# Values and block work of an attention double step as matmuls on row halves

**Trace summary.** One profiled execution on the slowest core, in us unless ns is written; L12 is line 12 of the kernel. 1 busy time (PEld: TensorE's weight loads), 2 busy tenths in 40 slices (PEclk: granted clock), 3 DMA queues, 4 the chain that ended last, 5 costly groups with the idle time before them and its releaser, 6 DMA issues.

```text
span 3021.7 us, 44762 instructions; the slowest of 8 cores (3010.0 to 3021.7 us)
## 1 busy us (share of the span) xinstructions
PE 2917.7 (97%) x14656; PEld 1159.5 (38%) x14656; DVE 1064.1 (35%) x1340; ACT 2214.0 (73%) x2237; POOL 714.2 (24%) x917
## 2 busy tenths in 40 slices
PE   6999999999999999999999999999999999999987
PEld 2444333333333333333333333333333333333333
DVE  2432333243225332442234322532243223432342
ACT  3313777888888888888888888888888888888611
POOL 0000000131232222331223123312223122312354
PEclk9999999999999999999999999999999999999999
DMA  9726876423563356434663356334633455245437
GB/s 282 249 89 157 152 145 129 150 98 130 159 214 129 129 182 195 172 122 126 201 199 105 134 183 217 126 130 157 223 130 127 138 197 188 105 143 194 156 98 230
DMA packets 119180, 482.71 MB, mean 160 GB/s; under 512 B 18096, under 2 KB 37680, under 8 KB 99120
## 3 DMA queue, kind: packets, MB, share of 16 engines
q0 software_dynamic: 67600, 240.21, 28.2%
q1 hardware_dynamic: 51360, 239.64, 22.8%
HBM read 453.60 MB, written 61.87 MB: 171 GB/s over the span
## 4 chain that ended last, share of the span: by engine, by line
PE 88%; issue 3%; ACT 3%; DMA 2%; DVE 2%; SPq 1%; POOL 1%; DVEq 0%; ACTq 0%; POOLq 0%
PE ps_od L325 31%; PE ps_s L304 18%; PE pf L382 14%; PE pf L401 14%; PE pf L285 3%; PE pf L351 3%; PE ps_s L234 3%; ACT es_sb L458 3%; PE pf L249 1%; PE ps_od L249 1%; SPq L733 1%; DMA xst<-xt 1%; DMA xst<-wv 0%; DMA v_sb<-v_scr 0%; DVE st_sb L612 0%
## 5 line engine op out<-in xcount | busy, mean ns | idle before, releaser
L458 ACT ACTIVATE es_sb<-ps_s 128x1024 bf16<-128x1024 f32 x2048 | 1981.6, 1021 | 460.6 <-PE ps_s L304 459.2
L325 PE MATMUL ps_od<-es_sb,v_sb 128*128 128x512 bf16 x4096 | 1063.2, 382 | 6.5 <-DVE raw_sb L586 3.7
L859 POOL DMA_DIRECT2D w_sb<-w_scr x768 | 416.2, 542 | 1475.9 <-PE pf L382 765.2
L304 PE MATMUL ps_s<-q_sb,k_sb 64*128 64x512 bf16 x4096 | 631.3, 381 | 38.5 <-ACT es_sb L458 26.3
L401 PE MATMUL pf<-w_sb,hT_sb 128*128 128x512 bf16 x2048 | 508.4, 379 | 6.1 <-DVE h_sb L690 4.9
L325 PEld LDWEIGHTS ps_od<-es_sb,v_sb 128*128 128x128 bf16 x4096 | 316.0, 97 | 501.1 <-issue 260.6
L382 PE MATMUL pf<-h1T_sb,w_sb 128*128 128x512 bf16 x2048 | 502.9, 382 | 4.0 <-DMA w_sb<-w_scr 3.1
L304 PEld LDWEIGHTS ps_s<-q_sb,k_sb 64*128 64x128 bf16 x4096 | 221.7, 92 | 556.3 <-issue 479.2
L677 DVE TENSOR_SCALAR hT_sb<-pf,b_pp 128x512 bf16<-128x512 f32 x256 | 190.2, 743 | 592.5 <-PE pf L382 592.3
L382 PEld LDWEIGHTS pf<-h1T_sb,w_sb 128*128 128x128 bf16 x2048 | 201.3, 98 | 249.3 <-issue 10.9
L401 PEld LDWEIGHTS pf<-w_sb,hT_sb 128*128 128x128 bf16 x2048 | 199.9, 98 | 249.7 <-issue 10.7
(11 more groups left out here) (62 smaller groups left out, 1081.2 us busy)
## 6 DMA issues: line engine op xcount, KB each, us to landing
w_sb<-w_scr POOLq DMA_DIRECT2D x768, 256.0 KB, 3.8
v_sb<-v_scr SPq DMA_DIRECT2D x64, 1536.0 KB, 8.5
k_sb<-k_scr SPq DMA_DIRECT2D x56, 1024.0 KB, 11.3
xst<-xt SPq DMA_DIRECT2D x16, 1024.0 KB, 12.4
w_scr<-w POOLq DMA_DIRECT2D x32, 512.0 KB, 10.5
h_sb<-x SPq DMA_DIRECT2D x32, 512.0 KB, 18.5
y<-h_sb SPq DMA_DIRECT2D x32, 512.0 KB, 3.3
v_scr<-vst POOLq DMA_DIRECT2D x8, 1536.0 KB, 7.5
```

What stands on the lines that cost most here:

```text
L304: m = e.matmul(ps_s[g % 2][:, hh * 512:(hh + 1) * 512], k_sb[p % 2][hh * 64:(hh + 1) * 64, kc * 128:(kc + 1) * 128], q_sb[hh * 64:(hh + 1) ...
L325: m = e.matmul(ps_od[hh][:], v_sb[b][:, v0:v0 + 128], es_sb[g % NES][:, hh * 512:(hh + 1) * 512], start=(kc == 0), stop=(kc == 31))
L458: e.activation(es_sb[g % NES][:], ps_s[g % 2][:], AF.Exp, scale=SCALE).then_inc(act_exp, 1)
L859: e.dma_start(w_sb[n % NW][:], src).then_inc(ld_w[n % NW], 16)
```

**Timings so far.**

- runs: 3024.81, 3208.86, 3472.92 us (median 3208.86)
- the profiled execution: 3023.19 us, span 3021.7 us
- spans of the eight cores: 3010.0 to 3021.7 us
- granted TensorE clock: 0.994 to 0.996 of full speed
- busy share of the span: PE 97%, weight loads 38%, ScalarE 73%, VectorE 35%, GpSimd 24%

**Computes.**

```
pattern = einsum('bhid,bhjd->bhij', k, q) / sqrt(64)
prob    = softmax(pattern, axis=-2)
out     = einsum('bhis,bhid->bhsd', prob, v)
x = layernorm(x + concat(out) @ Wo + bo)
x = layernorm(x + gelu(x @ w1 + b1) @ w2 + b2)
```

**Modification.** The 128 rows of a value matmul, and of a unit of other work, are split into `hi` and `lo`, two matmuls of 64 rows at `tile_position` 64 and 0 that add to the same bank. In a split double step J the order is: scores of chunk 2J; four times a `hi` half of the values of J - 2 beside a `lo` half of a unit of step J - 1; scores of chunk 2J + 1; four times a `lo` half of the values of J - 1 beside a `hi` half of a unit of step J. The first step of each pair of heads, and steps whose quota isn't four or that transpose, keep whole matmuls for their values and units. The waits on `act_exp`, `pe_s` and on the halves before are carried by the matmul or activation itself. `LAG` and `f2_order` put FFN2 units of one bank two in a row, `QUOTA` gets another zero step, and posts on the other engines start one step later.

```diff
...
-LAG = 2
+LAG = 4
...
-QUOTA = [4] * 16 + [0, 0] + [4] * 52 + [64, 4, 4, 30] + [4] * 53 + [6]
-L_GELU = (70, 73)
+QUOTA = [4] * 16 + [0, 0] + [4] * 4 + [0] + [4] * 48 + [64, 4, 4, 36] + [4] * 53
+L_GELU = (71, 74)
...
+ROWS = {"lo": slice(0, 64), "hi": slice(64, 128), "all": slice(0, 128)}
...
+def split(J):
+
+    if J >= ND or J % NDS == 0:
+        return False
+    if J < 2 * KG - 2:
+        return True
+    if J < 128 + START:
+        return False
+    l = (J - START) % 128
+    return QUOTA[l] == 4 and not U_T < CUM[l] <= U_F1
...
-    for h in range(LAG, NHC):
-        seq += [(1, h - LAG), (0, h)]
+    for h in range(LAG, NHC, 2):
+        seq += [(1, h - LAG), (1, h - LAG + 1), (0, h), (0, h + 1)]
...
+def same_bank(J0, J1):
+
+    return bool({fill_bank(J0, 2), fill_bank(J0, 3)} & {fill_bank(J1, 0), fill_bank(J1, 1)})
...
+        def pe_part(J, part):
+
+            if split(J):
+                return part
+            return "all" if part == "lo" else None
+
+        def pe_mm(e, out, lhsT, rhs, part, start, stop):
+            r = ROWS[part]
+            if part == "all":
+                return e.matmul(out, lhsT, rhs, start=start, stop=stop)
+            return e.matmul(out, lhsT[r, :], rhs[r, :], start=start and part == "hi",
+                            stop=stop and part == "lo", tile_position=(r.start, 0))
...
-            if g >= 2:
-                e.wait_ge(act_exp, g - 1)
             for hh in range(2):
                 m = e.matmul(ps_s[g % 2][:, hh * 512:(hh + 1) * 512],
                              k_sb[p % 2][hh * 64:(hh + 1) * 64, kc * 128:(kc + 1) * 128],
                              q_sb[hh * 64:(hh + 1) * 64, p * 512:(p + 1) * 512],
                              start=True, stop=True, tile_position=(hh * 64, 0))
+                if g >= 2 and hh == 0:
+                    m.wait_op(act_exp, g - 1, "sem-ge")
...
+            r = ROWS[part]
+
+            vals = v_sb[b][r, v0:v0 + 128]
+            probs = es_sb[g % NES][r, hh * 512:(hh + 1) * 512]
+            if part == "all":
+                m = e.matmul(ps_od[hh][:], vals, probs, start=(kc == 0), stop=(kc == 31))
+            else:
+                m = e.matmul(ps_od[hh][:], vals, probs, start=(kc == 0 and part == "lo"),
+                             stop=(kc == 31 and part == "hi"), tile_position=(r.start, 0))
+            if part == "lo" and i % 2:
+                m.then_inc(pe_lo, 1)
+            elif part == "hi" and i == 1:
+                m.then_inc(pe_hi, 1)
+            elif part != "lo" and i == 3:
+                m.then_inc(pe_pv, 1)
+            elif part == "all" and i == 1 and dj == NDS - 1:
+                m.then_inc(pe_o, 1)
+            return m
...
         def pe_program(e):
             pe_stage_a(e)
-            posts = []
+            first, second = [], []
+            n = 0
             for J in range(ND + 1):
+                pq = block_starts(J - 1)
+                if pq is not None:
+                    second.append(pe_post(e, pq, "lo"))
+                for post in second:
+                    next(post, None)
                 if J < ND:
                     pe_scores(e, 2 * J)
-                    pe_scores(e, 2 * J + 1)
-                if J:
-                    pe_values(e, J - 1)
-                if J < 2 * KG:
-                    pe_kproj(e, J)
+
+
+
+                values = J >= 2 and split(J - 1)
+                for i in range(4):
+                    if values and i % 2 == 0:
+                        m = pe_values(e, J - 2, "hi", i)
+                        late = i == 2 or same_bank(J - 1, J - 1)
+                        m.wait_op(pe_lo, 2 * n if late else 2 * n - 1, "sem-ge")
+                    if 1 <= J <= 2 * KG - 2:
+                        pe_kproj(e, J - 1, "lo", i)
+                    for post in second:
+                        next(post, None)
+                    if values and i % 2:
+                        pe_values(e, J - 2, "hi", i)
                 pq = block_starts(J)
                 if pq is not None:
-                    posts.append(pe_post(e, pq))
-                for post in posts:
+                    first.append(pe_post(e, pq, "hi"))
+                for post in first:
                     next(post, None)
-            for post in posts + [pe_post(e, NQ - 1)]:
+                if J < ND:
+                    pe_scores(e, 2 * J + 1)
+
+                part = "lo" if split(J) else "all"
+                for i in range(4):
+                    if J and i % 2 == 0:
+                        m = pe_values(e, J - 1, part, i)
+                        if part == "lo" and values:
+                            if i == 2 or same_bank(J - 1, J):
+                                m.wait_op(pe_pv, J - 1, "sem-ge")
+                            else:
+                                m.wait_op(pe_hi, n, "sem-ge")
+                    if J < 2 * KG - 2:
+                        pe_kproj(e, J, "hi", i)
+                    for post in first:
+                        next(post, None)
+                    if J and i % 2:
+                        pe_values(e, J - 1, part, i)
+                n += part == "lo" and J > 0
...
-            e.wait_ge(pe_s, g + 1)
-            e.activation(es_sb[g % NES][:], ps_s[g % 2][:], AF.Exp,
-                         scale=SCALE).then_inc(act_exp, 1)
+            e.activation(es_sb[g % NES][:], ps_s[g % 2][:], AF.Exp, scale=SCALE,
+                         ).wait_op(pe_s, g + 1, "sem-ge").then_inc(act_exp, 1)
...
                     act_exps(e, 2 * J)
-                    act_exps(e, 2 * J + 1)
-                pq = block_starts(J)
+                pq = block_starts(J - 1)
                 if pq is not None:
                     posts.append(act_post(e, pq))
                 for post in posts:
                     next(post, None)
+                if J < ND:
+                    act_exps(e, 2 * J + 1)
...
```

More of the change, by code:

```diff
@@ L39, with slot @@
 CUM = [sum(QUOTA[:i + 1]) for i in range(len(QUOTA))]
+ROWS = {"lo": slice(0, 64), "hi": slice(64, 128), "all": slice(0, 128)}
 def due(u):
     return next(i for i, c in enumerate(CUM) if c >= u)
+def slot(u):
+    l = due(u)
+    return 5 * l + 1 + min(u - 1 - (CUM[l - 1] if l else 0), 3)
+def split(J):
[7 more added lines that the diff above has]
+    return QUOTA[l] == 4 and not U_T < CUM[l] <= U_F1
 def group_base(pq):
@@ L60, with fill_bank @@
 F2_ENDS = (F2_SEQ.index((0, NHC - 1)) + 1, 64)
+def fill_bank(J, i):
+    if J < 2 * KG - 2:
+        return (J // 2 + 1) % 2
+    l = (J - START) % 128
+    u = CUM[l - 1] + i
+    if u < U_T:
+        return (u // 8) % 2
+    if u < U_F2:
+        return (G_F1 + (u - U_F1) // 8) % 2
+    return F2_SEQ[(u - U_F2) % 64][0]
+def same_bank(J0, J1):
+    return bool({fill_bank(J0, 2), fill_bank(J0, 3)} & {fill_bank(J1, 0), fill_bank(J1, 1)})
 CHUNKS = ([("x", 0, i) for i in range(2)] + [("q", 0, i) for i in range(4)]
@@ L136, in build @@
         pe_s, act_exp = sem("pe_s"), sem("act_exp")
-        pe_pv, pe_o = sem("pe_pv"), sem("pe_o")
+        pe_pv, pe_o, pe_lo = sem("pe_pv"), sem("pe_o"), sem("pe_lo")
+        pe_hi = sem("pe_hi")
         dve_raw, dve_dd = sem("dve_raw"), sem("dve_dd")
@@ L272, in pe_stage_a @@
                 m.then_inc(pe_k0, 1)
+            e.wait_ge(dve_k0, 7)
+            for J in (-2, -1):
+                for i in range(4):
+                    pe_kproj(e, J, "lo", i)
             e.wait_ge(dve_kap, 1)
@@ L276, in pe_stage_a, with pe_kproj @@
             e.wait_ge(dve_const, 3)
-        def pe_kproj(e, J):
-            n = J // 2
+        def pe_part(J, part):
[8 more added lines that the diff above has]
+                            stop=stop and part == "lo", tile_position=(r.start, 0))
+        def pe_kproj(e, J, part, i):
+            part = "all" if J < 0 else pe_part(J, part)
+            if part is None:
+                return
+            n = J // 2 + 1
             p, st = n // 8 + 1, n % 8
-            if J % 2 == 0 and n >= 2:
+            cc = 4 * (J % 2) + i
+            if cc == 0 and n >= 2 and part != "lo":
                 e.wait_ge(dve_fill, n - 1)
[L284 to L289, removed]
+            m = pe_mm(e, pf[n % 2][:],
+                      wk_sb[:, cc * E + p * 128: cc * E + (p + 1) * 128],
+                      xT[:, (st * 8 + cc) * 512:(st * 8 + cc + 1) * 512],
+                      part, cc == 0, cc == 7)
+            if cc == 7 and part != "hi":
                 m.then_inc(pe_fill, 1)
@@ L307, in pe_scores, with pe_values @@
                              start=True, stop=True, tile_position=(hh * 64, 0))
+                if g >= 2 and hh == 0:
+                    m.wait_op(act_exp, g - 1, "sem-ge")
             m.then_inc(pe_s, 1)
-        def pe_values(e, j):
+        def pe_values(e, j, part, i):
             pair, dj = j // NDS, j % NDS
             b = pair % 2
[L314 to L319, removed]
-                    e.wait_ge(dve_raw, 2 * (pair - 1) + hh + 1)
[L321 to L330, removed]
```

(101 more changed lines are left out.)

**Effect.** Faster: a run takes 4.6% less time than it did.

| | before | changed |
|---|---|---|
| the runs of the median, us | 3024.81, 3027.65, 3208.86, 3472.92 | 2881.16, 2886.47, 2894.15, 3366.12 |
| median, us | 3118.26 | 2890.31 |
| the profiled execution, us | 3023.19 | 2881.16 |
| median core's span in it, us | 3018.2 | 2872.5 |
| TensorE matmuls in it | 14656 | 21672 |

The ratio is 0.9541, with a 95% interval of 0.9489 to 0.9593. Executions in which a die was granted a lower clock and the time was longer (here 3208.86, 3472.92 and 3366.12 us) are in the medians alone, and the ratio and all that follows leave them out. The mean of the others fell from 3026.2 to 2887.3 us, by 139 us.

What follows compares the result with a forecast made beforehand. The prediction took TensorE as the bound: 877 split steps at 0.20 us each take 175 us off the profiled 3023 us, all else keeping its time. It forecast 2850 us, range 2800 to 2960.

Steps and rivals of the forecast that it cites:

- no longer switches between whole matmuls and row halves: In split double steps on TensorE: about 0.2 us a step, lost going from whole columns to row halves and back, disappears.
- pairs of halves at full rate: In a split step on TensorE: ten pairs of row halves at 0.213 to 0.217 us each.
- The rival: Split steps: halves overlap less closely, 0.27 us a pair, step 2.70 us, kernel about 3310 us; chance of slower 0.12.
- the issue of 20 matmuls a step: TensorE issue per step: matmuls rise from 12 to 20, each with its weight load, about 107 ns each; issue should hold.
- The split step at 2.13 to 2.17 us: Split double step on TensorE: ten pairs of row halves make 2.13 to 2.17 us, against 2.37 before.
- 877 steps at 0.20 us each, 175 us: Whole kernel: 877 of 1024 double steps are split, each saving 0.20 us, 175 us off the profiled 3023 us.
- the unsplit steps keep their time: Outside the split steps: unsplit steps, like stage A and the last block's tail, keep their time.
- a score every half step feeds ScalarE evenly: In a split step: ScalarE needs 1.94 us for two exponentials and, fed evenly, stays just under TensorE.

**Why the prediction was right in its mechanism and too high in its gain.**

The cause of the gain is what was forecast: TensorE bounds the step and no longer switches between whole matmuls and row halves. With whole matmuls the step takes 2.37 us with two switches and 2.58 us with four; with halves and no switch it takes 2.16. With all else of the change kept, but whole matmuls and the scores together as before, the kernel took 3018 us; with whole matmuls and the scores apart 3197; changed 2887. Thus a switch costs 0.105 us, and the two switches saved in most of 877 split steps are the gain.

- The forecast took pairs of halves at full rate, 0.213 to 0.217 us each: right. Eight pairs of halves with two weight loads each go at 0.216 us a pair. The rival, pairs at 0.27 us and a kernel of 3310 us, did not occur, and the issue of 20 matmuls a step held.
- The split step at 2.13 to 2.17 us: right in the FFN2 stretch (2.16), a little low in the others (2.18 and 2.21 by turns). There the units of neighbouring steps share a PSUM bank, and a half waits for the half before it to leave the bank; with FFN2's banks by turns FFN2's steps rose from 2.16 to 2.21 as well.
- The step that failed is the term "877 steps at 0.20 us each, 175 us", together with "the unsplit steps keep their time". The fall was 139 us, from 3026 to 2887. In the median core's span it was 146 us: against the kernel with whole matmuls, the scores together and otherwise the same schedule, the halves took off 139 (3011.1 to 2872.5), and the schedule took off the other 7.
  - The halves thus gave 36 us less than the term. 84 split steps follow one that isn't split and still do one phase with whole matmuls; 61 of them take about 2.38 us, and all together they gained nothing, where 84 times 0.20 is 17 us. The others gained 147 us, 0.186 a step and not 0.20, mainly because of the waits for a bank: 11 us less. The remaining 8 us are spread over the kernel (stage A is 3 us longer) and aren't explained.
  - The unsplit steps did not keep their time, and this came from the schedule. Steps 17 to 28 of each block were to lose about 7 us in all (35 split steps at 0.20) and gained 11. There ScalarE waits 2.44 us for VectorE's statistics, TensorE's clock falls to 0.50 behind it, and two steps take about 8.5 us for 4.3. With the two small activations put two steps later, that stretch fell by 25 us and the kernel to 2857 to 2865 us, 0.946 of the kernel before. The kernel with whole matmuls has this wait too, 2.12 us, at steps of 2.37 us as before: the stretch takes 214.2 us there, 194.7 before the change. Other stretches hid the loss: on whole matmuls the schedule took 14 us off the first 132 steps (chiefly since seven pairs of heads no longer wait for the k projection), 8.5 off GELU and 6 off the end. That gains and losses of the schedule cancel to 7 us is luck: the forecast weighed neither.
- The forecast held that a score every half step feeds ScalarE evenly and so keeps it just under TensorE: right that ScalarE stays below TensorE, wrong that the distance of the two scores is what does it. With the scores together ScalarE still waited 0.43 us for them in FFN1, and held them up by about 0.05 us at most after a short step. That kernel took 2937 us mainly because the scores no longer covered the change of row half within a bank.
- Waits carried by the matmuls were not in the sum, rightly: with whole matmuls and scores together they left the step at 2.37 us. FFN2's order was not in it either, wrongly: with halves and the old order the kernel took 2973 us, since both banks ended together and TensorE waited for VectorE.

**What to carry to other kernels.**

Where matmuls on row halves and whole ones alternate on a bound TensorE, read from the timeline how far the first matmul of each kind lies behind the last of the other; splitting the whole ones into pairs of halves removed that distance here, with the two halves of a pair in different banks and something between two halves of one bank. Count the steps at the edges, where a split step still meets a whole one. When a change moves work by a step, look again at every small instruction of another engine that stands in the queue ahead of what feeds TensorE: its wait may be new (here it came with the schedule, with and without the halves), and an idle TensorE may pay for it a second time in clock. To see what each part of a change is worth, run the new schedule without the new matmuls, and compare stretch by stretch: gains and losses in different stretches hide each other in the sum.

**What the runs showed of the hardware.**

A switch between whole matmuls and row halves cost 0.105 us, in either direction within 0.01 us, and with two or four of them in a step. Two half matmuls of 64 rows, each with its own weight load, took as long together (0.216 us) as one of 128 rows (0.217 us in the kernel before). After 2.6 us without a matmul (eight transposes stood just before), in a stretch that ran at 1.00 before, TensorE's granted clock was 0.50, its 1.2 GHz level, from 920.60 to 923.50 us of the changed kernel; with FFN2's banks by turns, 2.1 us without one were followed by 0.51 from 1094.80 to 1096.50 us.
